# Cross-attention kernel: the last maximum moved a quarter earlier, the shift rows moved up behind a pair of scores, three shift copies on VectorE and one on ScalarE

## Chip, cores and metric

One core of a Trainium2 chip. The metric is the device time of one execution in microseconds (us), compared by the median of several executions.

## What is computed

Cross-attention of 32 batches with 16 heads of 8 columns: 56 queries per batch against 1500 context rows of 128 columns, then a small feed-forward block on the 1792 query rows.

```python
x = x + xattn(ctx, ctx, layernorm(x))
x = x + ffn(layernorm(x))

k = split_heads(key @ Wk + bk); v = split_heads(value @ Wv + bv); q = split_heads(query @ Wq + bq)
scores = einsum('bhqd,bhkd->bhqk', q, k) / sqrt(8.)
attn = softmax(scores, axis=-1)
x = einsum('bhqk,bhkd->bhqd', attn, v) @ Wo + bo
...
h = relu(x @ W1[1] + b1[1]); out = h @ W2[1] + b2[1]
```

The softmax subtracts the row's maximum, so all maxima of a batch are needed ahead of its first score.

## The kernel before

The work is a software pipeline over the batches, written out by hand per engine: `@block.tensor`, `@block.scalar`, `@block.vector`, `@block.gpsimd` and `@block.sync` each run a `step(b)` for every batch, and semaphores alone tie them together. In step b, batch b has its scores, exponentials and most of its attention products; batch b+1 has its V projection and its row maxima; batch b+2 has its context transposed and its K projected; batch b-1 has its last products, its sums inverted and its result stored. b runs from -1 to 31, so that 31 steps hold both scores of one batch and maxima of the next.

A step has four quarters ("slots", `SLOTS`, L74), each of six half tiles of scores (`SU`). Context columns come in 12 tiles of 125; `score(b, n)` (L469) makes half a tile in two matmuls of 224 columns (L480), and ScalarE's `exponent(b, n)` (L642) turns it into probabilities (L647). There are two banks of scores, so that score n waits for exponential n-2. After the first two scores of a quarter TensorE runs a burst of 48 small matmuls, `attend` for three tiles (L485, L495).

The maxima of the next batch are 24 matmuls of 500 columns, `score_max` (L449, L457), each followed by a `reduce_max` on VectorE (L823, L825). They use three banks in turn: maximum n waits until VectorE has reduced maximum n-3 (L456). `MX_COUNTS` (L85) says how many stand at which place (`MX_PLACES`, L84) of each quarter: 6, 7, 7 and 4. The places are score numbers, "sums" and "attend" (around the transposes of the sums, ahead of the burst), "early" (ahead of the quarter's middle products) and "late" (behind its last products).

When all 24 are reduced, VectorE's `split_shift` (L828) takes the maximum of maxima (L831), rounds it (L835) and forms the rest (L837). TensorE's `shift_rows` (L461, L464) turns these into rows in bank `X_BANK[0]`, two matmuls. Four shift copies (`shift_copy`, L201) then move the rows into `q_pack`, two on VectorE (L865) and two on ScalarE (L692). The first score of batch b+1 (`score` with n == 0, L471 to L476) waits for both engines' copies.

`products` (L526) places transposes, K projections and V projections: V in three groups of eight matmuls (L445), behind the third quarter (`V_AT`, L81), in the middle of the last quarter, and at its end. All three V groups use one bank (`V_UNIT`, L153); group u waits until ScalarE's `store_v` (L650, L656) has stored group u-1 (L440). `turn_sums` (L500, L504) transposes the sums of batch b-1 in the last quarter, `invert_sums` (L806) inverts and spreads them over a mask on VectorE (L809, L811), `spread_inverse` (L508, L512) brings them back through TensorE, and `store_attn` (L815) multiplies.

GpSimd copies packed queries (L324) once all scores of a batch are issued, and masks and splits; SyncE moves k_hi and k_lo into `k_pack` by DMA (L252), the second part once GpSimd has raised `k_pack_ready`, and loads the context (L235).

The order at the end of TensorE's step, where the change is made:

```python
                        if n == 4:
                            maxima(slot, "early")
                            products(slot, EARLY)
...
                    if slot == LAST and inside(b, -1):
                        spread_inverse(bm)
                    if slot == LAST and inside(b, 1):
                        shift_rows(b1_)
                    products(slot, LATE)
                    maxima(slot, "late")
```

Of the kernel before, what the change touches and what calls it, by code (L numbers as in the profile page):

```python
# [42 lines left out]
def xattn_ffn_kernel(nc, x, ctx, Wk, bk, Wv, bv, Wq, bq, Wo, bo, W1, b1, W2, b2, out):  # L43
# [32 lines left out]
    LAST = SLOTS - 1  # L76
# [5 lines left out]


    MX_PLACES = (1, "sums", "attend", 2, 3, "early", 4, 5, "late")  # L84
    MX_COUNTS = ((0, 0, 0, 1, 1, 1, 1, 1, 1), (1, 0, 1, 1, 1, 0, 1, 1, 1), (1, 0, 1, 1, 1, 1, 1, 1, 0),  # L85
                 (1, 1, 1, 1, 0, 0, 0, 0, 0))
    MX_FIRST = [sum(sum(c) for c in MX_COUNTS[:s]) for s in range(SLOTS + 1)]
    assert MX_FIRST[-1] == MX
    K_LO_AT = {(1, 5): 0, (2, 0): 1, (2, 5): 2}
    O_AT = {0: 0, 1: 1, 2: 2}  # L90
    PARTS = ((0, 2), (2, UN))

    with ExitStack() as es:
        def sb(name, shape, dt=F32):
# [84 lines left out]
        shift_rowed, shift_stored = sem("shift_rowed"), [sem("shift_stored0"), sem("shift_stored1")]  # L179
# [17 lines left out]
        def inside(b, d=0):  # L197

            return not isinstance(b.n, int) or 0 <= b.n + d < B
# [161 lines left out]
        def _(pe):  # L361
# [107 lines left out]
            def score(b, n):  # L469
                t, half = n // 2, n % 2  # L470
                if n == 0:  # L471
                    for stored in shift_stored:
                        pe.wait_ge(stored, 2 * (b.n + 1))
                    pe.wait_ge(q_copied, b.n + 1)
                    if not inside(b, -1):
                        pe.wait_ge(k_ones_made, 2)  # L476
                if inside(b, -1) or n >= 2:
                    pe.wait_ge(exped, 2 * KT * b.n + n - 1)
                for g in range(2):
                    last = mm(ps[0:KP, S_BANK[half], GC * g:GC * g + GC],  # L480
                              k_pack[:, b.par, 2 * half + g, KP * t:KP * t + KP],
                              q_pack[:, b.par, 2 * half + g], start=True, stop=True)
                last.then_inc(scored, 1)
# [32 lines left out]
            def step(b, in_first=lambda: None):  # L516
                bm, b1_, b2_ = b.plus(-1), b.plus(1), b.plus(2)

                def maxima(slot, place):
                    if inside(b, 1):  # L520
                        at = MX_PLACES.index(place)
                        first = MX_FIRST[slot] + sum(MX_COUNTS[slot][:at])
                        for n in range(first, first + MX_COUNTS[slot][at]):
                            score_max(b1_, n)

                def products(slot, when):  # L526
                    if inside(b, 2):
                        for u in T_AT.get((slot, when), ()):
                            transpose_ctx(b, b2_, u)
                        for u in K_AT.get((slot, when), ()):  # L530
                            project_k(b, b2_, u)
                    if inside(b, 1):
                        for u in V_AT.get((slot, when), ()):
                            project_v(b, b1_, u)

                for slot in range(SLOTS):
                    for n in range(SU):
                        if n == 2:
                            maxima(slot, "sums")
                            if slot == LAST and inside(b, -1):  # L540
                                if inside(b, 2):
                                    pe.wait_ge(k_lo_stored, UN * (b2_.n + 1))
                                turn_sums(bm)
                            maxima(slot, "attend")

                            for t in range(ST):
                                if slot == 0 and inside(b, -1):
                                    attend(bm, KT - ST + t)
                                elif slot and inside(b):
                                    attend(b, ST * (slot - 1) + t)  # L550
                        if n == 4:
                            maxima(slot, "early")
                            products(slot, EARLY)
                            if slot in O_AT and inside(b) and not inside(b, 1):
                                project_rows(O_AT[slot], OUT_BANK[O_AT[slot]])
                        if n in MX_PLACES:
                            maxima(slot, n)
                        if inside(b):
                            score(b, SU * slot + n)
                    if slot == LAST and inside(b, -1):  # L560
                        spread_inverse(bm)
                    if slot == LAST and inside(b, 1):
                        shift_rows(b1_)
                    products(slot, LATE)
                    maxima(slot, "late")
                    if slot == 1:
                        in_first()
# [54 lines left out]
        def _(act):  # L622
# [50 lines left out]
            def step(b, in_first=lambda slot: None):  # L673
                b1_, b2_ = b.plus(1), b.plus(2)
                def stores(slot, when):
                    if inside(b, 2):
                        for u in T_AT.get((slot, when), ()):
                            store_ctx_t(b, b2_, u)
                        for u in K_AT.get((slot, when), ()):
                            store_k_hi(b, b2_, u)  # L680
                    if inside(b, 1):
                        for u in V_AT.get((slot, when), ()):
                            store_v(b, b1_, u)

                for slot in range(SLOTS):
                    for n in range(SU):
                        if n == 4:
                            stores(slot, EARLY)
                        if slot == LAST and n == 5 and inside(b, 1):
                            act.wait_ge(shift_rowed, b1_.n + 1)  # L690
                            for c in (2, 3):
                                copy(*shift_copy(b1_, c)).then_inc(shift_stored[1], 1)  # L692
                        if inside(b):
                            exponent(b, SU * slot + n)
                    stores(slot, LATE)
                    in_first(slot)
# [50 lines left out]
        def _(dve):  # L747
# [98 lines left out]
            def step(b, in_first=lambda: None):  # L846
                bm, b1_, b2_ = b.plus(-1), b.plus(1), b.plus(2)
                for slot in range(SLOTS):
                    if slot == 0 and inside(b, -1):
                        store_acc(bm)  # L850
                    for n in range(MX_FIRST[slot], MX_FIRST[slot + 1]):
                        at = slot, n - MX_FIRST[slot]
                        if at in K_LO_AT and inside(b, 2):
                            store_k_lo(b2_, K_LO_AT[at])
                            if K_LO_AT[at] == 1:
                                in_first()
                        if at == (LAST, sum(MX_COUNTS[LAST][:3])) and inside(b, -1):
                            invert_sums(bm)
                        if inside(b, 1):
                            reduce_max(b1_, n)  # L860
                    if slot == LAST and inside(b, 1):
                        split_shift(b1_)
                        dve.wait_ge(shift_rowed, b1_.n + 1)
                        for n in (0, 1):
                            vec.tensor_copy(*shift_copy(b1_, n)).then_inc(shift_stored[0], 1)  # L865
                    if slot == LAST and inside(b, -1):
                        store_attn(bm)
# [72 lines left out]
```

## Time and profile before

| | |
|---|---|
| median of three runs | 839.0 us (837.13 to 839.0) |
| the profiled execution's own time | 842.82 us |
| its span, first to last instruction | 841.1 us |
| TensorE busy (matmuls) | 805.7 us, 96% of the span |
| VectorE busy | 667.9 us, 79% |
| ScalarE busy | 556.9 us, 66% |
| GpSimd busy | 434.9 us, 52% |
| mean granted TensorE clock | 0.992 of full speed |

Busy time of TensorE is a sum over matmuls whose ends the profiler models, so that neighbours overlap a little. Engines are called PE (TensorE matmuls), PEld (TensorE weight loads), DVE (VectorE), ACT (ScalarE), POOL (GpSimd) and SP (SyncE; SPq and POOLq are issues of their queues). In a timeline, a row has the start, the duration in us, the engine, the line of the code, the operation, what is written from what, the shape and how many like instructions in a row it merges; in brackets stands how long the engine stood idle before it, and who ended that.

### The profile page before, as it was taken

Reading aid. Unit: us, or ns where it says so; the run is one execution under the profiler, and the core shown is the slowest. Engines: PE = TensorE matmul, PEld = TensorE weight load, DVE = VectorE, ACT = ScalarE, POOL = GpSimd, SP = SyncE. Lnnn points to the kernel's source line nnn. Section 1 sums busy time; section 2 is a strip of 40 time slices with the busy share of each in tenths; the row PEclk is TensorE's granted clock in tenths of the full one; section 3 lists DMA queues with packets and bytes.
Section 4 is the critical chain, followed back from the end, with each engine's and each line's share of the span. In section 5 each row is a group of like instructions: output and inputs, shape, how many; then the busy total and the mean of one; then the engine's idle time right before and its main releaser. Section 6 shows DMA issues by size and latency. Waiting matters only on the chain.

```text
span 841.1 us, 29851 instructions
## 1 busy us (share of the span) xinstructions
PE 805.7 (96%) x10221; PEld 683.9 (81%) x10221; DVE 667.9 (79%) x1290; ACT 556.9 (66%) x1148; POOL 434.9 (52%) x692
## 2 busy tenths in 40 slices
PE   3689999999999999999999999999999999999988
PEld 2378888888888888888888888888888888888865
DVE  4777888787888887878888878787888887888854
ACT  2447676767676667676676777676767676767663
POOL 6754555654456566544565655445656644555000
PEclk9979999999999999999999999999999999999999
DMA  4655555555555655555555545655555555555101
GB/s 142 157 149 139 153 132 145 138 143 138 145 151 131 157 136 132 145 140 146 149 149 142 134 122 136 156 149 149 147 141 132 132 145 141 149 133 126 32 3 44
DMA packets 58719, 112.10 MB, mean 133 GB/s; under 512 B 19490, under 2 KB 42404, under 8 KB 58692
## 3 DMA queue, kind: packets, MB, share of 16 engines
q1 hardware_dynamic: 46404, 100.72, 46.2%
q0 software_dynamic: 12288, 11.03, 5.3%
q8 instruction: 16, 0.26, 0.1%
q14 instruction: 11, 0.09, 0.0%
HBM read 26.02 MB, written 0.92 MB: 32 GB/s over the span
## 4 chain that ended last, share of the span: by engine, by line
PE 92%; DVE 2%; DMA 2%; POOL 1%; ACT 1%; issue 1%; SPq 0%; POOLq 0%; ACTq 0%
PE ps L457 24%; PE ps L480 22%; PE ps L495 19%; PE ps L445 10%; PE ps L418 5%; PE ps L433 3%; PE ps L436 3%; PE ps L434 2%; DMA ctx_rows<-in_ctx_dram 1%; PE ps L592 1%; PE ps L504 1%; PE ps L600 1%; PE ps L464 1%; DVE mx L825 1%; PE ps L512 1%
## 5 line engine op out<-in xcount | busy, mean ns | idle before, releaser
L647 ACT ACTIVATE probs<-ps 125x448 f32<-125x448 f32 x768 | 383.2, 553 | 200.5 <-PE ps L480 198.8
L825 DVE TENSOR_REDUCE mx<-ps 112x1 f32<-112x500 f32 x768 | 475.0, 671 | 43.4 <-PE ps L457 38.3
L457 PE MATMUL ps<-k_pack,q_mx 96*112 96x500 f32 x768 | 322.8, 422 | 2.4 <-DVE mx L825 1.4
L480 PEld LDWEIGHTS ps<-q_pack,k_pack 128*125 128x125 f32 x1536 | 266.7, 188 | 45.4 <-issue 10.4
L480 PE MATMUL ps<-q_pack,k_pack 128*125 128x224 f32 x1536 | 294.1, 281 | 6.3 <-issue 2.2
L348 POOL DMA_DIRECT2D q_mx<-q_diag x384 | 189.1, 500 | 7.0 <-issue 6.3
L495 PE MATMUL ps<-probs,v_ext 125*32 125x112 f32 (+1 forms) x6144 | 173.7, 261 | 0.0
L457 PEld LDWEIGHTS ps<-k_pack,q_mx 96*112 96x112 f32 x768 | 136.3, 178 | 37.4 <-issue 15.0
L495 PEld LDWEIGHTS ps<-probs,v_ext 125*32 125x32 f32 (+1 forms) x6144 | 141.3, 104 | 26.3 <-issue 14.9
L324 POOL CAST q_pack<-q_mx 96x896 fp32r<-96x896 f32 x32 | 29.6, 926 | 199.0 <-PE ps L480 193.6
L312 POOL TENSOR_TENSOR c_lo<-ctx_t,c_hi 128x500 fp32r<-128x500 f32 x93 | 117.5, 1263 | 17.1 <-POOL c_hi L309 17.1
L309 POOL CAST c_hi<-ctx_t 128x500 fp32r<-128x500 f32 x93 | 55.7, 599 | 110.3 <-ACT ctx_t L662 100.0
L445 PE MATMUL ps<-wv_sb,ctx_t 128*125 128x128 f32 x768 | 103.6, 279 | 0.1
L445 PEld LDWEIGHTS ps<-wv_sb,ctx_t 128*125 128x125 f32 x768 | 93.5, 191 | 0.4 <-ACT v_ext L656 0.2
L670 ACT ACTIVATE k_hi<-ps,bk_sb 128x500 fp32r<-128x500 f32 x96 | 65.4, 681 | 26.1 <-PE ps L436 25.1
L843 DVE SCALAR_TENSOR_TENSOR k_lo<-ps,bk_sb,k_hi 128x500 fp32r<-128x500 f32 x96 | 70.5, 735 | 12.5 <-ACT k_hi L670 12.1
L656 ACT COPY v_ext<-ps 125x512 f32<-125x512 f32 x96 | 56.1, 584 | 13.5 <-PE ps L445 12.0
L662 ACT COPY ctx_t<-ps 128x500 f32<-128x500 f32 x96 | 53.3, 589 | 16.9 <-PE ps L418 13.3
L418 PE MATMUL ps<-ident,ctx_rows 125*128 125x125 f32 x384 | 53.0, 275 | 7.7 <-DMA ctx_rows<-in_ctx_dram 7.7
L418 PEld LDWEIGHTS ps<-ident,ctx_rows 125*128 125x128 f32 x384 | 44.8, 144 | 10.9 <-issue 8.4
L804 DVE COPY acc_sb<-ps 128x224 f32<-128x224 f32 x32 | 12.5, 392 | 46.0 <-PE ps L495 46.0
L865 DVE CAST q_pack<-ps 32x224 fp32r<-32x224 f32 x64 | 24.6, 385 | 29.3 <-PE ps L464 28.3
(86 smaller groups left out, 478.6 us busy)
## 6 DMA issues: line engine op xcount, KB each, us to landing
k_pack<-k_hi SPq DMA_DIRECT2D x256, 125.0 KB, 2.4
ctx_rows<-in_ctx_dram SPq DMA_DIRECT2D x32, 750.0 KB
k_pack<-k_lo SPq DMA_DIRECT2D x128, 125.0 KB, 2.4
k_pack<-k_hi SPq DMA_DIRECT2D x256, 62.5 KB, 2.0
q_mx<-q_diag POOLq DMA_DIRECT2D x384, 28.0 KB, 2.2
k_pack<-k_lo SPq DMA_DIRECT2D x128, 62.5 KB, 2.0
x_sb<-in_x_dram SPq DMA_DIRECT2D x1, 896.0 KB, 5.6
out_dram<-probs SPq DMA_DIRECT2D x3, 256.0 KB, 2.3
```

Of the source, the lines that this page charges most:

```text
L312: nc.gpsimd.tensor_tensor(c_lo[:, cols], ctx_t[:, b2_.par, cols], c_hi[:, cols].bitcast(F32), ALU.subtract).then_inc(c_lo_made, 1)
L348: pool.dma_start(q_mx[R * term:R * term + R, b2_.par, g].bitcast(F32), q_diag[R * g:R * g + R, part].rearrange("p i q -> p (i q)").bitcast ...
L418: last = nc.tensor.transpose(ps[:, bank, KP * s:KP * s + KP], ctx_rows[:, b2_.par, UT * u + s], ident[0:KP, 0:KP])
L445: last = mm(ps[0:KP, V_UNIT[u], D * s:D * s + D], ctx_t[:, b1_.par, KP * t:KP * t + KP], wv_sb[:], start=True, stop=True)
L457: mm(ps[0:PC, X_BANK[n % len(X_BANK)], 0:UC], q_mx[:, b1_.par, p // 2, PC * (p % 2):PC * (p % 2) + PC], k_pack[0:3 * R, b1_.par, p // 2, U ...
L480: last = mm(ps[0:KP, S_BANK[half], GC * g:GC * g + GC], k_pack[:, b.par, 2 * half + g, KP * t:KP * t + KP], q_pack[:, b.par, 2 * half + g] ...
L495: last = mm(ps[R * j:R * j + hi - lo, O_BANK, PC * i:PC * i + PC], v_ext[:, b.par, t, j, lo:hi], probs[0:KP, 2 * (t % RING) + j // 2, GC * ...
L647: nc.scalar.activation(probs[0:KP, 2 * (t % RING) + half], ps[0:KP, S_BANK[half], 0:HALF], ACT.Exp, scale=SCALE).then_inc(exped, 1)
L656: copy(dst, src).then_inc(v_stored, 1)
L670: nc.scalar.activation(k_hi[:, UC * u:UC * u + UC], ps[:, K_UNIT[u], 0:UC], ACT.Identity, bias=bk_sb[:]).then_inc(k_hi_stored, 1)
L825: vec.tensor_reduce(mx[:, n % PAIRS, n // PAIRS:n // PAIRS + 1], ps[0:PC, X_BANK[n % len(X_BANK)], 0:UC], AX.X, ALU.max).then_inc(max_redu ...
L843: vec.scalar_tensor_tensor(k_lo[:, cols], ps[:, K_UNIT[u], 0:UC], bk_sb[:], k_hi[:, cols].bitcast(F32), ALU.add, ALU.subtract).then_inc(k_ ...
```

## The change

It has four parts. The fourth maximum of the last quarter moves to the "late" place of the third quarter, behind its V products. The shift rows move from behind the last score and the spread of the inverse to the place ahead of the last quarter's middle V products, that is, behind the scores n = 2 and n = 3. VectorE inverts the sums behind `split_shift` and no longer ahead of the last reduction. VectorE makes shift copies 0, 1 and 2, ScalarE only copy 3, now ahead of the store of the middle V products; the waits of the first score count accordingly.

```diff
--- before.py
+++ after.py
@@ -82,13 +82,14 @@
 
 
     MX_PLACES = (1, "sums", "attend", 2, 3, "early", 4, 5, "late")
-    MX_COUNTS = ((0, 0, 0, 1, 1, 1, 1, 1, 1), (1, 0, 1, 1, 1, 0, 1, 1, 1), (1, 0, 1, 1, 1, 1, 1, 1, 0),
-                 (1, 1, 1, 1, 0, 0, 0, 0, 0))
+    MX_COUNTS = ((0, 0, 0, 1, 1, 1, 1, 1, 1), (1, 0, 1, 1, 1, 0, 1, 1, 1), (1, 0, 1, 1, 1, 1, 1, 1, 1),
+                 (1, 1, 1, 0, 0, 0, 0, 0, 0))
     MX_FIRST = [sum(sum(c) for c in MX_COUNTS[:s]) for s in range(SLOTS + 1)]
     assert MX_FIRST[-1] == MX
     K_LO_AT = {(1, 5): 0, (2, 0): 1, (2, 5): 2}
     O_AT = {0: 0, 1: 1, 2: 2}
     PARTS = ((0, 2), (2, UN))
+    SHIFT_PIECES = ((0, 1, 2), (3,))
 
     with ExitStack() as es:
         def sb(name, shape, dt=F32):
@@ -469,8 +470,8 @@
             def score(b, n):
                 t, half = n // 2, n % 2
                 if n == 0:
-                    for stored in shift_stored:
-                        pe.wait_ge(stored, 2 * (b.n + 1))
+                    for stored, pieces in zip(shift_stored, SHIFT_PIECES):
+                        pe.wait_ge(stored, len(pieces) * (b.n + 1))
                     pe.wait_ge(q_copied, b.n + 1)
                     if not inside(b, -1):
                         pe.wait_ge(k_ones_made, 2)
@@ -550,6 +551,8 @@
                                     attend(b, ST * (slot - 1) + t)
                         if n == 4:
                             maxima(slot, "early")
+                            if slot == LAST and inside(b, 1):
+                                shift_rows(b1_)
                             products(slot, EARLY)
                             if slot in O_AT and inside(b) and not inside(b, 1):
                                 project_rows(O_AT[slot], OUT_BANK[O_AT[slot]])
@@ -559,8 +562,6 @@
                             score(b, SU * slot + n)
                     if slot == LAST and inside(b, -1):
                         spread_inverse(bm)
-                    if slot == LAST and inside(b, 1):
-                        shift_rows(b1_)
                     products(slot, LATE)
                     maxima(slot, "late")
                     if slot == 1:
@@ -684,12 +685,12 @@
 
                 for slot in range(SLOTS):
                     for n in range(SU):
+                        if slot == LAST and n == 4 and inside(b, 1):
+                            act.wait_ge(shift_rowed, b1_.n + 1)
+                            for c in SHIFT_PIECES[1]:
+                                copy(*shift_copy(b1_, c)).then_inc(shift_stored[1], 1)
                         if n == 4:
                             stores(slot, EARLY)
-                        if slot == LAST and n == 5 and inside(b, 1):
-                            act.wait_ge(shift_rowed, b1_.n + 1)
-                            for c in (2, 3):
-                                copy(*shift_copy(b1_, c)).then_inc(shift_stored[1], 1)
                         if inside(b):
                             exponent(b, SU * slot + n)
                     stores(slot, LATE)
@@ -854,14 +855,15 @@
                             store_k_lo(b2_, K_LO_AT[at])
                             if K_LO_AT[at] == 1:
                                 in_first()
-                        if at == (LAST, sum(MX_COUNTS[LAST][:3])) and inside(b, -1):
-                            invert_sums(bm)
                         if inside(b, 1):
                             reduce_max(b1_, n)
                     if slot == LAST and inside(b, 1):
                         split_shift(b1_)
+                    if slot == LAST and inside(b, -1):
+                        invert_sums(bm)
+                    if slot == LAST and inside(b, 1):
                         dve.wait_ge(shift_rowed, b1_.n + 1)
-                        for n in (0, 1):
+                        for n in SHIFT_PIECES[0]:
                             vec.tensor_copy(*shift_copy(b1_, n)).then_inc(shift_stored[0], 1)
                     if slot == LAST and inside(b, -1):
                         store_attn(bm)
```

## Rows read from the trace of the kernel before

**Rows 1.** The page: busy us (share of the span) and instructions of each engine.

```profile
PE 805.7 (96%) x10221; PEld 683.9 (81%) x10221; DVE 667.9 (79%) x1290; ACT 556.9 (66%) x1148; POOL 434.9 (52%) x692
```

**Rows 2.** Line L464, shift rows: count, ns min/median/max, first and last start us.

```profile
L464 PE MATMUL ps<-ident_r,shift x64: 221/287/463, 52.0 to 797.3; 112*128 112x112 f32 x64
```

**Rows 3.** TensorE's timeline, last quarter of one step: start us, us.

```profile
409.98 0.48 PE L457 MATMUL ps<-k_pack,q_mx 96*112 96x500 f32 x1
410.40 1.36 PE L495 MATMUL ps<-probs,v_ext 125*32 125x112 f32 x48
411.68 0.48 PE L457 MATMUL ps<-k_pack,q_mx 96*112 96x500 f32 x1
412.01 0.59 PE L480 MATMUL ps<-q_pack,k_pack 128*125 128x224 f32 x4
412.44 1.04 PE L445 MATMUL ps<-wv_sb,ctx_t 128*125 128x128 f32 x8
413.24 0.77 PE L480 MATMUL ps<-q_pack,k_pack 128*125 128x224 f32 x4
...
413.97 0.41 PE L464 MATMUL ps<-ident_r,shift 112*128 112x112 f32 x2
414.22 1.10 PE L445 MATMUL ps<-wv_sb,ctx_t 128*125 128x128 f32 x8
415.47 0.91 PE L480 MATMUL ps<-q_pack,k_pack 128*125 128x224 f32 x4 [0.15 <-issue]
416.30 1.36 PE L495 MATMUL ps<-probs,v_ext 125*32 125x112 f32 x48
```

**Rows 4.** TensorE's timeline in the last batch, which has no maxima.

```profile
800.88 0.70 PE L480 MATMUL ps<-q_pack,k_pack 128*125 128x224 f32 x4
801.41 1.06 PE L399 MATMUL ps<-wo_sb,attn 128*128 128x128 f32 x8
802.23 0.68 PE L480 MATMUL ps<-q_pack,k_pack 128*125 128x224 f32 x4
```

**Rows 5.** VectorE's timeline in the same quarter as rows 3.

```profile
408.68 3.01 DVE L825 TENSOR_REDUCE mx<-ps 112x1 f32<-112x500 f32 x5
...
412.21 0.68 DVE L825 TENSOR_REDUCE mx<-ps 112x1 f32<-112x500 f32 x1
412.92 0.18 DVE L831 TENSOR_REDUCE neg_max<-mx 112x8 f32<-112x24 f32 x1
...
413.34 0.17 DVE L837 TENSOR_TENSOR shift<-neg_max,shift 112x8 fp32r<-112x8 f32 x1
414.42 0.80 DVE L865 CAST q_pack<-ps 32x224 fp32r<-32x224 f32 x2 [0.90 <-PE ps L464]
```

**Rows 6.** ScalarE's timeline in the same quarter.

```profile
412.50 0.98 ACT L647 ACTIVATE probs<-ps 125x448 f32<-125x448 f32 x2 [1.95 <-PE ps L480]
413.52 0.59 ACT L656 COPY v_ext<-ps 125x512 f32<-125x512 f32 x1
...
414.57 0.70 ACT L692 CAST q_pack<-ps 32x224 fp32r<-32x224 f32 x2
415.30 0.55 ACT L647 ACTIVATE probs<-ps 125x448 f32<-125x448 f32 x1
```

**Rows 7.** The chain of waits in the same quarter: start us, us, what.

```profile
409.25 0.23 PE ps L457
```

**Rows 8.** The timeline of TensorE's weight loads, where the last V group starts.

```profile
414.17 0.30 PEld L445 LDWEIGHTS ps<-wv_sb,ctx_t 128*125 128x125 f32 x2
```

**Rows 9.** The timeline of SyncE's issues and GpSimd, one step.

```profile
406.68 1.16 SPq L252 DMA_DIRECT2D k_pack<-k_hi  x2
...
414.52 0.93 POOL L324 CAST q_pack<-q_mx 96x896 fp32r<-96x896 f32 x1 [6.52 <-PE ps L480]
...
422.12 0.27 SPq L235 DMA_DIRECT2D ctx_rows<-in_ctx_dram  x1
```

**Rows 10.** Line L445, V matmuls: for whom their engine sat idle, us, times.

```profile
  ACT v_ext L656: 0.2, 1
```

## The prediction

> **What bounds the kernel now.** The page comes first: TensorE is busy for 805.7 of 841.1 us [rows 1]. Part of that is modelled ends, so the question is where in a step it stands still. The shift rows' line gives the period: 64 matmuls, two per batch, so 31 intervals from 52.0 to 797.3, 24.04 us each [rows 2]. The steps of the loop are alike, and one of them, around 414 us, is read closely, TensorE's timeline first [rows 3]. What the reader is to see there is the step boundary. The last eight V matmuls end at 415.32. Behind the eight V matmuls before them, which end at 413.48, scores start at 413.24, which is 0.24 ahead of the modelled end. So the next batch's scores could start at 415.08, but they start at 415.47. Their group then lasts 0.91, where an unhindered group of four behind eight such matmuls lasts 0.68 [rows 4]. Together that is 0.39 + 0.23 = **0.62 us lost per step**, 18.6 us over 30 steps: the most that this place can give.
>
> VectorE's and ScalarE's timelines say who is late [rows 5, 6]. The shift copies run on VectorE from 414.42 to 415.22 and on ScalarE from 414.57 to 415.27; the first scores wait for both pairs. ScalarE's two copies also push its last exponential of the batch to 415.30 to 415.85, for which the second score waits. All of them follow the shift rows, which start at 413.97 and were not late for their data: the split that they need ends at 413.51. They are late because they stand behind V matmuls, scores and the spread of the inverse.
>
> **The change, part by part.** All times are in this step, in which nothing moves up to the end of its last k_lo.
>
> *VectorE's chain.* Reductions 19 to 23 of the step (counted from 1) start at 408.68 and end at 411.69: one per (3.01 - 0.67) / 4 = 0.585. Reduction 24 could start at 408.68 + 5 x 0.585 = 411.60, but the inversion of the sums stands in front and it starts at 412.21: 0.61. With the inversion behind the split it starts at 411.60 if its matmul is done. From its start to the split's end it is 413.51 - 412.21 = 1.30, so the split ends at 412.90, 0.61 earlier. In this, the maximum of maxima waits out reduction 24 (412.21 + 0.68, then 412.92), while a reduction follows another after 0.585. The Trainium skill ("VectorE: DVE Perf Modes", section "The DRAIN you can't avoid") says that a semaphore between VectorE operations costs nothing extra; by it the split would end some 0.13 earlier and the sum would be about 842. The row shows the dearer case, and the sum goes by the row.
>
> *The moved maximum.* It adds no matmul. But each maximum has one of three banks and waits for the reduction three before its own. Before, the third one of the last quarter starts at 409.98, right behind reduction 20's end (408.68 + 0.585 + 0.67 = 409.93, and 0.05 for the release) [rows 3, 5]. Now one more (0.23 each [rows 7]) has been issued ahead of that place, and the one there needs reduction 21, which ends at 410.52. So it starts at 410.57 where its natural place is 410.21, and the 48 matmuls of the burst, 0.42 behind it, start at 410.99 in place of 410.40. Of these 0.59, 0.23 is the moved matmul and 0.36 is new waiting. The result is there at 411.05, in time for reduction 24 at 411.60.
>
> *Shift rows behind the two halves.* The burst's successor starts 1.28 behind its start, at 412.27. It was the fourth maximum (0.33 until the scores); now it is the four score matmuls, which take 0.53 behind a burst [rows 4]. So shift rows could start at 412.80. They wait for the split at 412.90 + 0.05 = 412.95: a **new wait of 0.15**, with the middle eight V matmuls, two scores, the spread and all else of TensorE queued behind it. How long the rows hold TensorE when their weight load comes after a wait is not shown; unhindered they take 0.25 (413.97 to 414.22), and their whole modelled group takes 0.41. As neither row is nearer I take the middle, 0.33, and keep both ends. So the V matmuls start at 413.28 in place of 412.44, **0.84 later**, and end at 414.32.
>
> *What this delays.* All V products use one bank, so the last eight wait until ScalarE has stored the middle eight. Before, that store runs from 413.52, 0.04 behind the matmuls, to 414.11, and the last eight's weight load starts at 414.17 [rows 6, 8]. So they were already released by it, and the shift rows stood in time that TensorE would mostly have waited anyway. Now the shift rows are paid in full in front, and the store runs from 414.36 to 414.95. From its end to the last V matmul's end it is 415.32 - 414.11 = 1.21: 416.16. Scores start 0.24 ahead, at 415.92. Unhindered, their group lasts 0.68, and the next burst starts 0.08 ahead of its end (416.38 and 416.30), at 416.52. Before it started at 416.30: **+0.22 us per step**.
>
> *What is covered.* VectorE inverts the sums (0.61) and then makes three copies (0.40 each) from about 413.6 to 414.8. ScalarE's two exponentials of the halves run from 412.86 (0.49 behind the scores' start, and 0.10 for the burst in front) to 413.84, its one copy until 414.20, and it then waits for the V matmuls until 414.36: 0.16 to spare, beyond which every hundredth counts. Its last two exponentials (0.98) end by 414.95 + 0.98 = 415.93, ahead of the second score, some 0.3 behind 415.92. So no copy ends a wait any more; if that cover went, the boundary's 0.62 would come back. The batch's last scores are done some 0.75 later, which releases GpSimd's copy at 414.52 and then SyncE's second half of k_pack. GpSimd had stood idle for 6.52 in front of it, and SyncE's last issue of the step, at 422.12, lies 8 us ahead of the next step's first (406.68 + 24.04) [rows 9]. These queues get no new instructions, and I cost them at nothing. The wait counts, the copies' new split and their places in the code add no work.
>
> **Sum.** Of the 31 steps that have the change, the last has no k_lo and is unlike this one, so I count 30: 30 x 0.22 = 6.6 us on the profiled execution's 842.8 us. That execution lies 3.8 above the median of 839.0; from the median it gives 845.6, rounded to **845.5**. With 0.25 and 0.41 for the rows it is 843.2 and 848.0; another 0.1 in the releases on either side gives 840 to 851.
>
> **Rivals.** *The gap simply closes (faster).* If the last V matmuls did not wait for the store, TensorE would run on: middle scores at 414.08, the last V matmuls 0.73 later as from 413.24 to the shift rows at 413.97, less the 0.09 that those scores lost to ScalarE (0.77 against 0.68): 414.72. Then 0.80 to scores, 415.52, and the burst at 416.12, 0.18 ahead of before: 5.4 us less. With exponentials taking part of that back I price it at **835.5**. It decides from the point at which the middle store ends ahead of 414.7, a quarter of a microsecond before the end that I work out. For it: over the whole span only one wait of V matmuls for that store is booked, 0.2 us [rows 10]. Against it: the weight load at 414.17, 0.06 behind the store's end. The Trainium skill ("Perfetto Trace Analysis", section "Optimization Strategy") would have one find the gaps of the most contended engine and make what blocks them start sooner, and that is this rival; the trace so far shows the gap, and also who would be late next.
>
> *Nothing to measure.* With the rows at 0.25 and 0.1 less in the releases behind split and store, +0.22 shrinks to 0.04 per step: 840.
>
> *More is lost.* ScalarE's copy stands in front of the store of V and of an exponential. If the shift rows came over 0.16 later than worked out, that engine would hold the store too; 0.2 per step more makes 851.5.
>
> A difference under 0.3% (2.5 us) is taken as none that a measurement of this kernel can tell.
>
> **How the numbers follow.** Forecast, slower: 0.58, its own range 842 to 850. More is lost: 0.06. Nothing to measure: 0.15. The gap closes: 0.21, from 833 to 836.5. For the forecast speaks that the chain from reduction 19 to the burst hangs together by measured distances; for the faster side, that the result is a small difference of larger terms. That gives faster 0.21, same 0.15, slower 0.64. A range from 835.5 to 850 leaves out about half of the faster case and the worst one.
>
> **What would show it.** Right: shift rows start some 0.05 behind the split's end, with a wait; the last maximum of the last quarter starts 0.05 behind a reduction; the last V matmuls' weight load starts behind the store's end; scores follow V matmuls at the boundary without a gap; the mean period is 24.15 to 24.35. Wrong: shift rows that do not wait, V matmuls that follow the spread at once, or a period under 24.0.

## The result

The changed kernel takes 851.8 us (median of four executions, 850.5 to 852.9), where the kernel before takes 838.6: a ratio of 1.0153, 95% interval 1.0126 to 1.018, **13 us slower**. Measured again on another chip it is 852.3 against 837.6, 1.0159 (1.0136 to 1.0182). The direction was forecast, the size not: 845.5 was predicted, and the range ended at 850.

The profiled executions differ by less: spans of 848.8 and 841.1, 7.7 us, close to the 6.6 of the forecast. That is the first thing to explain.

The step first. This is TensorE's timeline in the last quarter and at the boundary of one step of the changed kernel; its lines are numbered one higher than those of before. The step's last k_lo starts at 411.97 where it started at 408.02 in [rows 3, 5, 6], so 3.95 is to be taken off for a comparison.

```profile
413.35 0.48 PE L458 MATMUL ps<-k_pack,q_mx 96*112 96x500 f32 x1
...
413.93 0.48 PE L458 MATMUL ps<-k_pack,q_mx 96*112 96x500 f32 x1
...
414.52 0.48 PE L458 MATMUL ps<-k_pack,q_mx 96*112 96x500 f32 x1
414.92 1.36 PE L496 MATMUL ps<-probs,v_ext 125*32 125x112 f32 x48
416.21 0.69 PE L481 MATMUL ps<-q_pack,k_pack 128*125 128x224 f32 x4
416.91 0.43 PE L465 MATMUL ps<-ident_r,shift 112*128 112x112 f32 x2
417.18 1.09 PE L446 MATMUL ps<-wv_sb,ctx_t 128*125 128x128 f32 x8
...
418.94 1.14 PE L446 MATMUL ps<-wv_sb,ctx_t 128*125 128x128 f32 x8
419.84 0.68 PE L481 MATMUL ps<-q_pack,k_pack 128*125 128x224 f32 x4
420.44 1.36 PE L496 MATMUL ps<-probs,v_ext 125*32 125x112 f32 x48
```

VectorE's and ScalarE's timelines there:

```profile
412.62 3.60 DVE L826 TENSOR_REDUCE mx<-ps 112x1 f32<-112x500 f32 x6
416.25 0.18 DVE L832 TENSOR_REDUCE neg_max<-mx 112x8 f32<-112x24 f32 x1
...
416.68 0.17 DVE L838 TENSOR_TENSOR shift<-neg_max,shift 112x8 fp32r<-112x8 f32 x1
...
417.46 1.23 DVE L867 CAST q_pack<-ps 32x224 fp32r<-32x224 f32 x3
```

```profile
417.80 0.34 ACT L691 CAST q_pack<-ps 32x224 fp32r<-32x224 f32 x1
418.30 0.58 ACT L657 COPY v_ext<-ps 125x512 f32<-125x512 f32 x1 [0.16 <-PE ps L446]
```

The reader sees three maxima spread out, each started when a reduction has ended (413.35, 413.93, 414.52), a burst at 414.92, shift rows that start at 416.91 right behind the split's end (416.68 + 0.17 = 416.85), and last V matmuls at 418.94 behind the end of the store (418.30 + 0.58 = 418.88). At the boundary the scores (419.84) follow the V matmuls at once and last 0.68, in place of the 0.91 of [rows 3]. Less 3.95, the forecast links are:

| | forecast | measured |
|---|---|---|
| burst of the last quarter | 410.99 | 410.97 |
| split ends | 412.90 | 412.90 |
| shift rows start | 412.95 | 412.96 |
| middle V matmuls start | 413.28 | 413.23 |
| their store | 414.36 to 414.95 | 414.35 to 414.93 |
| boundary's scores start | 415.92 | 415.89 |
| next burst starts | 416.52 | 416.49 |

That next burst started at 416.30 before, so this step is 0.19 longer; the mean over 29 steps follows below. For whom the V matmuls' engine sat idle, over the whole span (us, times; a row of the V matmuls' line):

```profile
  ACT v_ext L657: 10.0, 34
```

That was 0.2, once [rows 10].

Where the other 6 us went is seen when the span is cut at the shift rows (their starts in the traces, us). c_before and c_after are the two kernels, profiled again on one chip:

| | before | c_before | after | c_after |
|---|---|---|---|---|
| first shift rows start | 51.95 | 51.71 | 50.20 | 52.18 |
| first interval | 24.65 | 22.49 | 25.84 | 26.76 |
| mean of the next 29 | 24.09 | 24.12 | 24.34 | 24.34 |
| last interval | 21.90 | 21.89 | 21.72 | 21.71 |
| from there to the span's end | 43.90 | 42.20 | 45.02 | 45.03 |
| span | 841.1 | 837.6 | 848.8 | 851.5 |
| mean granted clock | 0.992 | 0.998 | 0.992 | 0.990 |

c_after less c_before is 13.9: 29 steps make 6.5 (0.22 each), the first interval 4.3 and the tail 2.8; the first start adds 0.5 and the last interval takes 0.2 off. Of the tail, 1.1 is only the mark: the shift rows stand some 1.0 earlier in a step of the changed kernel (412.96 against 413.97), and without a slow stretch its tail is 43.3 (f_first_old below) against 42.2. That 1.1 belongs to the first step, which so costs 5.9 (4.3 + 0.5 + 1.1), and 1.7 is left for the tail. Both show in the granted clock. Here is the first step's end, TensorE's timeline of c_after and then of c_before, and below each the row of the view by stretches from 51.0 to 61.2 (us, busy time per engine, granted clock as PEclk, DMA share, GB/s):

```profile
52.18 0.68 PE L465 MATMUL ps<-ident_r,shift 112*128 112x112 f32 x2 [1.91 <-DVE shift L838]
52.65 2.02 PE L446 MATMUL ps<-wv_sb,ctx_t 128*125 128x128 f32 x8
55.35 2.07 PE L446 MATMUL ps<-wv_sb,ctx_t 128*125 128x128 f32 x8 [0.67 <-ACT v_ext L657]
```

```profile
51.00:61.20 10.20, 8.35 (x34) 7.41 (x35) 4.17 (x10) 3.48 (x7) 1.96 (x3) 0.50 0.56 133
```

```profile
49.64 1.04 PE L445 MATMUL ps<-wv_sb,ctx_t 128*125 128x128 f32 x8
51.71 0.43 PE L464 MATMUL ps<-ident_r,shift 112*128 112x112 f32 x2 [1.03 <-DVE shift L837]
51.98 1.09 PE L445 MATMUL ps<-wv_sb,ctx_t 128*125 128x128 f32 x8
```

```profile
51.00:61.20 10.20, 9.26 (x102) 7.96 (x103) 7.20 (x16) 7.34 (x17) 6.18 (x8) 1.00 0.53 124
```

In step -1 there are no scores to fill waits. In c_before TensorE has V matmuls while it waits for the split, and stands idle for 1.03 ahead of the shift rows; the clock stays at 2.4 GHz. In c_after the V matmuls stand behind that wait: TensorE is idle for 1.91, then for 0.67 until ScalarE has stored the middle group. From 51.0, within the first of these two pauses (50.27 to 52.18), the granted clock is 0.50 (1.2 GHz) for 10.2 us, and eight V matmuls last 2.0 where they last 1.1. The Trainium skill ("TensorE: Matmul & The Clock Gate", section "What's actually happening") describes a gate with these two levels that activity releases; the rows agree, with the numbers given.

The first profile of the kernel before had the slow stretch too: TensorE waited 2.27 ahead of its first shift rows, the first interval is 24.65, and the matmuls at the boundary of step -1 are as slow as those above. Nearly all of its timed executions were without: c_before's eleven have mean clocks from 0.996 to 1.000, and of the 50 of the kernel before that were timed beside the experiments, five took 842.2 to 844.3 at 0.988 to 0.994. All nine of the changed kernel have 0.990 or 0.992.

### The profile page after: what moved, and what is told of

Same layout as the page of the kernel before. It is cut to its first block, busy times and chain, and to the rows that moved or that the text cites. A ratio compares the mean times of both kernels' runs of the same rounds, so it can differ in the third digit from the quotient of the medians.

```text
span 848.8 us, 29837 instructions
## 1 busy us (share of the span) xinstructions
PE 817.1 (96%) x10221; PEld 685.7 (81%) x10221; DVE 678.0 (80%) x1322; ACT 550.3 (65%) x1116; POOL 434.6 (51%) x692
## 4 chain that ended last, share of the span: by engine, by line
PE 92%; ACT 3%; DVE 3%; DMA 1%; issue 1%; SPq 0%
PE ps L458 24%; PE ps L496 19%; PE ps L481 19%; PE ps L446 11%; PE ps L419 5%; PE ps L434 2%; PE ps L435 2%; PE ps L437 2%; ACT v_ext L657 2%; PE ps L465 2%; DVE mx L826 2%; DMA ctx_rows<-in_ctx_dram 1%; PE ps L593 1%; PE ps L505 1%; PE ps L601 1%; DVE probs L768 1%
## 5 line engine op out<-in xcount | busy, mean ns | idle before, releaser
L826 DVE TENSOR_REDUCE mx<-ps 112x1 f32<-112x500 f32 x768 | 472.0, 672 | 43.3 <-PE ps L458 38.1
L458 PE MATMUL ps<-k_pack,q_mx 96*112 96x500 f32 x768 | 328.0, 428 | 3.2 <-DVE mx L826 2.1
L481 PEld LDWEIGHTS ps<-q_pack,k_pack 128*125 128x125 f32 x1536 | 260.8, 188 | 36.4 <-issue 6.3
L481 PE MATMUL ps<-q_pack,k_pack 128*125 128x224 f32 x1536 | 284.8, 278 | 1.7 <-ACT probs L648 1.7
L446 PE MATMUL ps<-wv_sb,ctx_t 128*125 128x128 f32 x768 | 105.6, 281 | 2.4 <-ACT v_ext L657 0.9
L867 DVE CAST q_pack<-ps 32x224 fp32r<-32x224 f32 x96 | 37.1, 387 | 4.0 <-PE ps L465 1.0
```

The lines of the kernel that those rows point to most:

```text
L446: last = mm(ps[0:KP, V_UNIT[u], D * s:D * s + D], ctx_t[:, b1_.par, KP * t:KP * t + KP], wv_sb[:], start=True, stop=True)
L458: mm(ps[0:PC, X_BANK[n % len(X_BANK)], 0:UC], q_mx[:, b1_.par, p // 2, PC * (p % 2):PC * (p % 2) + PC], k_pack[0:3 * R, b1_.par, p // 2, U ...
L481: last = mm(ps[0:KP, S_BANK[half], GC * g:GC * g + GC], k_pack[:, b.par, 2 * half + g, KP * t:KP * t + KP], q_pack[:, b.par, 2 * half + g] ...
L826: vec.tensor_reduce(mx[:, n % PAIRS, n // PAIRS:n // PAIRS + 1], ps[0:PC, X_BANK[n % len(X_BANK)], 0:UC], AX.X, ALU.max).then_inc(max_redu ...
```

## The experiments

Ratios are to the kernel before on the same chip; periods are means of the 29 intervals of the table.

**Control: c_before**, no edit.

> The kernel before, unchanged, as a control. The forecast was +6.6 us, the measured difference of medians is +13.1, but the two profiled executions differ by only 7.7 (spans 848.8 and 841.1), about 0.25 per step. Theory (steps): the change costs some 0.25 us in each of 30 steps, and the other 5 us lie in how single executions of one kernel scatter, from chip to chip or between an execution that is profiled and one that is only timed; then this control's own executions scatter by 3 to 5 us. Rival (outside the steps): all executions of the kernel before agree within 2 us and the extra 5 us are real, somewhere that the profiled steps do not show. Ratio to itself 1.000 for both.

837.95 against 837.57, ratio 0.9991 (0.9969 to 1.0012). Its own executions lie from 836.4 to 840.0. So 842.8, the profiled execution that the forecast summed from, was not a usual one, and the excess of the timed executions is real: theory and rival each held in part, since the steps cost what the profile shows and the rest lies outside them.

**c_after**, no edit.

> The changed kernel, unchanged, on the same chip as its control. Theory (steps): 7 to 8 us over the kernel before when both are taken on one chip and both as executions of one kind, period 24.34 against 24.09. Rival (outside the steps): 13 us again, with the period of both as it was.

Ratio 1.0159, period 24.34 against 24.12 on the same chip. The steps cost as the profile showed, and the time is 14 us all the same: the rival on the time, the theory on the period. It led to the table and the clock above.

**e_bank: the last V group in a bank of its own.**

```diff
-        T_UNIT, K_UNIT, V_UNIT = (A_BANK, B_BANK, A_BANK), (B_BANK, A_BANK, B_BANK), 3 * (A_BANK,)
+        T_UNIT, K_UNIT, V_UNIT = (A_BANK, B_BANK, A_BANK), (B_BANK, A_BANK, B_BANK), (A_BANK, A_BANK, X_BANK[1])
...
-                if u:
+                if u == 1:
                     pe.wait_ge(v_stored, UN * b1_.n + u)
...
+                if n == 1 and inside(b1_, -1):
+                    pe.wait_ge(v_stored, UN * b1_.n)
```

> The changed kernel, but the last V group goes to the second of the three banks of the maxima, so that it does not wait for the store of the middle group. Theory (the V bank's hand-over is what turns the gain into a loss): the last V matmuls start some 0.25 to 0.35 earlier in the step, scores follow at once, and the step gets 0.3 shorter: 0.05 to 0.15 under the kernel before, 9 us under the changed one, that is about 835 where the kernel before is 838.6. Rival (the maxima's waits and the shift rows' wait of 0.5 us are the loss, the hand-over is a by-product): the wait only moves to the scores, which then wait for ScalarE's exponentials, and the step stays within 0.1 of 24.34.

841.56, ratio 1.0059 (1.0037 to 1.0081). TensorE's timeline:

```profile
411.92 0.36 PE L515 MATMUL ps<-ident,inv_mask 112*128 112x112 f32 x2
412.12 1.05 PE L446 MATMUL ps<-wv_sb,ctx_t 128*125 128x128 f32 x8
412.92 0.77 PE L483 MATMUL ps<-q_pack,k_pack 128*125 128x224 f32 x4
413.62 1.36 PE L498 MATMUL ps<-probs,v_ext 125*32 125x112 f32 x48
```

The last V matmuls follow the spread at once (412.12) and the period falls to 24.13, by 0.21: without the hand-over of the bank nearly all of the step's loss is gone. But not 0.3, and the burst at 413.62 is no earlier in the step than it was in the kernel before (8.26 behind the start of the last k_lo, and 8.28 before). The boundary's group lasts 0.77, not 0.68. A part of the rival's account is right: scores then wait for exponentials. The time missed 835 also because the clock fell in places: the tail had a slow stretch (44.8), and the timed executions have mean clocks of 0.986 to 0.998.

**e_behind_v: shift rows behind the middle V matmuls.**

```diff
                             maxima(slot, "early")
+                            products(slot, EARLY)
                             if slot == LAST and inside(b, 1):
                                 shift_rows(b1_)
-                            products(slot, EARLY)
...
+                        if n == 4:
+                            stores(slot, EARLY)
                         if slot == LAST and n == 4 and inside(b, 1):
...
-                        if n == 4:
-                            stores(slot, EARLY)
```

> The changed kernel, but the shift rows stand behind the middle V matmuls and not ahead of them, with ScalarE's copy behind the store of that group. Theory (hand-over): the middle V matmuls start 0.4 earlier, at once behind the two halves, the store and the last V group follow 0.4 earlier, and the step is 0.3 to 0.45 shorter than the changed kernel's, limited then by three copies on VectorE that end just ahead of the first scores: 0.1 to 0.2 under the kernel before, 833 to 836. Rival (the maxima's waits are the loss): as the burst still starts 0.58 later, not more than 0.15 of the step comes back, and the kernel stays 3 us or more slower than before.

841.57, ratio 1.0047 (1.0027 to 1.0066), period 24.13, so 0.2 and not 0.3 to 0.45. TensorE's and then ScalarE's timeline:

```profile
411.00 0.41 PE L465 MATMUL ps<-ident_r,shift 112*128 112x112 f32 x2
...
411.93 1.13 PE L446 MATMUL ps<-wv_sb,ctx_t 128*125 128x128 f32 x8
412.85 0.91 PE L481 MATMUL ps<-q_pack,k_pack 128*125 128x224 f32 x4
```

```profile
410.25 0.98 ACT L648 ACTIVATE probs<-ps 125x448 f32<-125x448 f32 x2 [2.17 <-PE ps L481]
411.28 0.59 ACT L657 COPY v_ext<-ps 125x512 f32<-125x512 f32 x1
411.89 0.34 ACT L693 CAST q_pack<-ps 32x224 fp32r<-32x224 f32 x1
412.25 0.98 ACT L648 ACTIVATE probs<-ps 125x448 f32<-125x448 f32 x2
```

Shift rows wait for nothing (411.00), the last V matmuls start at 411.93, and yet the boundary's group lasts 0.91. ScalarE is busy without a pause from 410.25 to 413.23 with two exponentials, the store, the copy and two exponentials, and the second score waits for the last of them. This chain starts with the two halves behind the burst, which the moved maximum has put 0.58 later. That e_bank ends at 24.13 for the same reason is an argument so far; h_copies4 below tests it.

**f_first_old: the first step alone in the order of before.**

```diff
-                            if slot == LAST and inside(b, 1):
+                            if slot == LAST and inside(b, 1) and inside(b):
                                 shift_rows(b1_)
...
+                    if slot == LAST and inside(b, 1) and not inside(b):
+                        shift_rows(b1_)
                     products(slot, LATE)
```

ScalarE's copy is ordered likewise.

> The changed kernel, but its first step (b = -1, which has no scores) keeps the order of before: shift rows behind the middle V matmuls, ScalarE's copy behind the store. Theory (clock): the excess over the 0.23 to 0.25 per step is a stretch at half of the TensorE clock at 51 us, which the changed kernel has in both profiles, because TensorE there waits for the split and, right behind eight V matmuls, again for the store; without that second pause the stretch at half clock goes, the first interval between shift rows falls from 26 to 26.8 back to 22.5, and the time falls by 3.5 to 4.5 us, from 852.3 to about 848. Rival (steps): the first step adds no more than any other, and the time falls by under 0.5 us.

846.59, ratio 1.0099 (1.0084 to 1.0115): 0.6% or 5 us of the changed kernel's excess are gone, a little more than expected, by an edit to one of 33 steps. TensorE's timeline:

```profile
50.87 0.43 PE L465 MATMUL ps<-ident_r,shift 112*128 112x112 f32 x2 [1.03 <-DVE shift L844]
51.14 1.09 PE L446 MATMUL ps<-wv_sb,ctx_t 128*125 128x128 f32 x8
```

The V matmuls behind the shift rows last 1.09 at the full clock, the first interval is 22.00, the period stays 24.34. The tail is 43.3, without a slow stretch, so 1.7 of the 7.7 us between this profile and c_after's (843.8 against 851.5) lie there.

**f_first_new: the kernel before with its first step alone changed.**

```diff
+                            if slot == LAST and inside(b, 1) and not inside(b):
+                                shift_rows(b1_)
                             products(slot, EARLY)
...
-                    if slot == LAST and inside(b, 1):
+                    if slot == LAST and inside(b, 1) and inside(b):
                         shift_rows(b1_)
```

> The kernel before, but in its first step (b = -1) alone the shift rows stand ahead of the middle V matmuls. Theory (clock): the stretch at half clock appears around 51 us in all executions, the first interval grows from 22.5 to 25 or 26, and the time grows by 3 to 4.5 us with a step of 24.10 as before. Rival (steps): less than 0.5 us, one step's share.

844.55, ratio 1.007 (1.0055 to 1.0084), 6 us, more than expected; period 24.10. In its profile 5.0 of them lie in the first interval (27.54 against c_before's 22.49) and 1.7 in a tail with a slow stretch (43.9 against 42.2). TensorE's timeline:

```profile
51.51 0.68 PE L464 MATMUL ps<-ident_r,shift 112*128 112x112 f32 x2 [1.91 <-DVE shift L839]
51.98 2.02 PE L445 MATMUL ps<-wv_sb,ctx_t 128*125 128x128 f32 x8
54.68 2.07 PE L445 MATMUL ps<-wv_sb,ctx_t 128*125 128x128 f32 x8 [0.68 <-ACT v_ext L658]
```

The two pauses and the matmuls of 2.0 us are those of c_after. Taken out of one kernel and put into the other, the same place of the first shift rows moves the time by 5 and 6 us, about 5 without the tail: the term is shown.

**g_max_back: the maximum back behind the burst.**

```diff
-    MX_COUNTS = ((0, 0, 0, 1, 1, 1, 1, 1, 1), (1, 0, 1, 1, 1, 0, 1, 1, 1), (1, 0, 1, 1, 1, 1, 1, 1, 1),
-                 (1, 1, 1, 0, 0, 0, 0, 0, 0))
+    MX_COUNTS = ((0, 0, 0, 1, 1, 1, 1, 1, 1), (1, 0, 1, 1, 1, 0, 1, 1, 1), (1, 0, 1, 1, 1, 1, 1, 1, 0),
+                 (1, 1, 1, 1, 0, 0, 0, 0, 0))
```

> The changed kernel with the moved maximum put back behind the burst of the last quarter. Theory (hand-over; the moved maximum is what lets the shift rows stand where they stand): reduction 24 again waits for its matmul, the split ends 0.6 later, shift rows wait about 1.0 instead of 0.06 to 0.15, and the step grows by 0.5 to 0.6 against the changed kernel: period 24.85 to 24.95, about 869. Rival (the three maxima that wait for reductions, 0.36, are the loss): those waits go, the burst starts 0.58 earlier, and the step is no longer than the changed kernel's, at best that of before.

868.34, ratio 1.0362 (1.0345 to 1.0379), period 24.95, as the theory had it. TensorE, and the last reduction on VectorE:

```profile
424.11 0.48 PE L458 MATMUL ps<-k_pack,q_mx 96*112 96x500 f32 x1
...
426.00 0.43 PE L465 MATMUL ps<-ident_r,shift 112*128 112x112 f32 x2 [0.97 <-DVE shift L838]
```

```profile
424.63 0.68 DVE L826 TENSOR_REDUCE mx<-ps 112x1 f32<-112x500 f32 x1 [0.52 <-PE ps L458]
```

Reduction 24 sat idle for 0.52 until its matmul, and shift rows waited 0.97. With this maximum behind the burst, the moved inversion of the sums gains nothing: reduction 24 starts 0.52 behind its matmul here (424.11 to 424.63), and 0.53 behind it in the kernel before (411.68 to 412.21 [rows 3, 5]), where the inversion stood in that wait.

**n_behind_v: the kernel before, with the shift rows moved behind the middle V matmuls, and three copies on VectorE.**

```diff
                             products(slot, EARLY)
+                            if slot == LAST and inside(b, 1):
+                                shift_rows(b1_)
...
-                    if slot == LAST and inside(b, 1):
-                        shift_rows(b1_)
...
-                            for c in (2, 3):
+                            for c in SHIFT_PIECES[1]:
```

VectorE makes copies 0, 1 and 2, and ScalarE makes copy 3 behind the store.

> The kernel before (four maxima in the last quarter, inversion ahead of the last reduction) with the shift rows alone moved, behind the middle V matmuls, and three copies on VectorE and one on ScalarE behind the store. Theory: shift rows wait about 0.3 for the split (413.51 in the step of the trace of before), the middle V group and its store are where they were, so that the last V group waits for nothing, ScalarE's last exponential ends 0.4 earlier, and the first scores follow the V matmuls: 0.25 to 0.35 off each step, period 23.75 to 23.85, about 828 to 830 against 837.6. Rival (ScalarE's chain of two exponentials, store, copy and two exponentials sets the boundary, whatever the place of the shift rows): period 24.0 to 24.1 and no difference, as in the two kernels with 24.12 so far.

831.85, ratio 0.9938 (0.9914 to 0.9961), period 23.87, just above the 23.75 to 23.85 expected: **0.6% faster than the kernel before**. TensorE's timeline:

```profile
407.13 1.04 PE L446 MATMUL ps<-wv_sb,ctx_t 128*125 128x128 f32 x8
408.26 0.43 PE L465 MATMUL ps<-ident_r,shift 112*128 112x112 f32 x2
...
409.21 1.05 PE L446 MATMUL ps<-wv_sb,ctx_t 128*125 128x128 f32 x8
410.08 0.69 PE L481 MATMUL ps<-q_pack,k_pack 128*125 128x224 f32 x4
410.71 1.36 PE L496 MATMUL ps<-probs,v_ext 125*32 125x112 f32 x48
```

Shift rows wait, since the V matmuls of 1.04 end at 408.17 and the next could have started at 407.93; but this wait of 0.3 stands behind the V matmuls whose store is needed, not in front. The last V matmuls (409.21) follow unhindered, and the scores (410.08, group 0.69) start 0.07 behind the 410.01 that these V matmuls would allow. From e_behind_v this kernel differs only by the place of one maximum and of the inversion: 23.87 against 24.13, so in this order those two parts of the change cost 0.26 a step. What the third copy on VectorE adds was not tested by itself.

**h_copies4: e_bank, with ScalarE freed.**

```diff
-    SHIFT_PIECES = ((0, 1, 2), (3,))
+    SHIFT_PIECES = ((0, 1, 2, 3),)
...
-                        if n == 4:
+                        if n == 4 and slot != LAST:
                             stores(slot, EARLY)
...
+                    if slot == LAST:
+                        stores(slot, EARLY)
                     stores(slot, LATE)
```

> The changed kernel with the last V group in its own bank, and in the last quarter ScalarE freed: all four shift copies on VectorE, the store of the middle V group behind the batch's last exponential. Theory (with the bank alone the step of 24.13 is set by ScalarE's chain of two exponentials, store, copy and two exponentials, which starts 0.6 late with the burst): that chain ends 0.3 or more earlier, the scores at the boundary follow unhindered, and the step gets 0.1 to 0.15 shorter, period 23.98 to 24.03, 3 to 4 us under the kernel with the bank alone at the same granted clock. Rival (TensorE's own order, with the waits of maxima and shift rows of 0.5, sets 24.13): no more than 0.05 per step.

838.19, ratio 0.9991 (0.9972 to 1.001), period 23.98, 0.15 under e_bank: ScalarE's chain was what held 24.13. TensorE's timeline at the boundary:

```profile
412.66 1.05 PE L446 MATMUL ps<-wv_sb,ctx_t 128*125 128x128 f32 x8
413.47 0.67 PE L483 MATMUL ps<-q_pack,k_pack 128*125 128x224 f32 x4
414.07 1.36 PE L498 MATMUL ps<-probs,v_ext 125*32 125x112 f32 x48
```

Group and burst follow unhindered. The step is now 0.14 shorter than that of the kernel before (24.12), but the time is the same: in the profile the slow stretches take it back (first interval 24.45, tail 44.4), and the executions have mean clocks of 0.988 to 0.998.

**n_score4: shift rows of n_behind_v between the last two scores** (in step -1, which has no scores, they stay behind the middle V matmuls).

```diff
                             score(b, SU * slot + n)
+                            if slot == LAST and n == 4 and inside(b, 1):
+                                shift_rows(b1_)
```

> The faster kernel found so far (the kernel before with the shift rows alone behind the middle V matmuls, three copies and one), with the shift rows one pair of matmuls later, between the last two scores, so that their wait of 0.3 for the split is filled. Theory (the three copies on VectorE end just ahead of the first scores, at 409.95 where these start at 410.08 in the profile): the wait goes from the shift rows but comes back at the first scores, and the step gains at most 0.08: period 23.80 to 23.88, 829 to 832. Rival (TensorE's own order sets the step): the 0.2 is gained whole, period 23.67, 825 to 826.

831.48, ratio 0.9914 (0.9893 to 0.9935), period 23.88: no change to n_behind_v in the steps, 0.9% under the kernel before. TensorE, and the copies on VectorE:

```profile
407.88 0.43 PE L465 MATMUL ps<-ident_r,shift 112*128 112x112 f32 x2
...
408.62 1.05 PE L446 MATMUL ps<-wv_sb,ctx_t 128*125 128x128 f32 x8
409.70 0.69 PE L481 MATMUL ps<-q_pack,k_pack 128*125 128x224 f32 x4
```

```profile
408.35 1.22 DVE L868 CAST q_pack<-ps 32x224 fp32r<-32x224 f32 x3 [0.52 <-PE ps L465]
```

The wait is filled, but the last V matmuls at 408.62 would let scores start at 409.42, and they start at 409.70, behind the copies' end at 409.57. Counted from the start of the step's last k_lo (402.34 here, 402.72 in n_behind_v), the copies end after 7.23 and the scores start after 7.36 in both kernels. So VectorE's chain, down to its three copies, looks like the bound of both; no run tests it.

## Why the prediction was right or wrong

*The step* was right in place and size: links within 0.05 us, +0.22 forecast, +0.22 to +0.25 measured in the mean (+0.19 in this step). The new wait of the burst's maximum, the shift rows' wait, the store as the releaser of the last V matmuls, the boundary's gap closed and outweighed: all show. The row chosen for the split held too: six reductions from 412.62 last 3.60, and the maximum of maxima waits them out (416.25). By the Trainium skill's sentence on semaphores ("VectorE: DVE Perf Modes", "The DRAIN you can't avoid") it would start some 0.12 earlier, at 416.13 (an estimate: 412.62 + 6 x 0.585); the row decides. *The middle of 0.25 and 0.41* for the shift rows, 0.33, was 0.06 too dear: they held TensorE for 0.27 (416.91 to 417.18).

*What failed is the sum.* "Of the 31 steps that have the change, the last has no k_lo and is unlike this one, so I count 30": 32 steps have shift rows, one pair for each batch [rows 2], and step -1, which has them and V matmuls but no scores, was not priced at all. There the same edit lengthens TensorE's pause ahead of the shift rows from 1.03 to 1.91 and adds one of 0.67, the granted clock falls to 1.2 GHz, and the kernel pays about 5 us (f_first_old, f_first_new), nearly as much as in all other steps together (6.5). The slow stretch of 1.7 in the tail was not in the sum either. *The reference* hid it: "That execution lies 3.8 above the median". I took this for a constant offset. It was the same kind of slow stretch, present in the profiled execution of before, in its first step (24.65 against 22.49) and its tail (43.9 against 42.2), and absent from nearly all timed ones. The trace showed it: the interval of 24.65 at the start was not compared with the others. That the two profiled spans differ by 7.7, close to the forecast, is luck: both hold these stretches.

*The rivals.* "The gap simply closes" named the deciding point correctly, the store of the middle V group; but its price was too good. With that wait gone the step only comes back to 24.13, since ScalarE's exponentials take over, and only with those freed too does it fall below the kernel before, to 23.98. "More is lost" gave the right time by a wrong cause: ScalarE's copy ended at 418.14, ahead of the end of the V matmuls that the store had to wait for (417.18 + 1.09 = 418.27).

*Open.* A stretch of 3.4 us at half clock some 18.8 us ahead of the end appears in the first profile of before, in both profiles of the changed kernel and in four others, not in c_before, f_first_old, g_max_back, n_behind_v and n_score4, although the code there is the same. It costs 1.7 us (45.0 against 43.3 in the tail of the changed kernel with and without it). What decides it was not found. Nor was it followed up why steps alternate between 24.29 and 24.39.

## What to carry to other kernels

An operation that waits should stand behind the work whose result others need, not ahead of it: in the changed kernel the same two shift rows cost 0.2 us per step more ahead of eight matmuls than behind them (24.34 against 24.13). When a gap is closed, follow the freed work to the next shared bank and the next engine's list before counting the gain. Price the first and last passes of a pipeline on their own, as they lack the work that hides waits, and check whether the profiled execution is like the timed ones before a difference is added to it.

## What the runs showed of the hardware

TensorE's pause ahead of the first shift rows, in step -1, has three lengths in the twelve profiles. With 1.03 the granted clock stayed at 1.00 (c_before, e_behind_v, f_first_old, n_behind_v, n_score4). With 2.27, in the first profile of before, it fell to 0.50. With 1.91 it fell in five (both profiles of the changed kernel, f_first_new, g_max_back, h_copies4), for 6.8 to 10.2 us, and stayed at 1.00 in e_bank. The shift rows of before, e_bank and h_copies4 (0.43 at full clock, 0.68 where it has fallen):

```profile
51.95 0.68 PE L464 MATMUL ps<-ident_r,shift 112*128 112x112 f32 x2 [2.27 <-DVE shift L837]
```

```profile
49.96 0.43 PE L467 MATMUL ps<-ident_r,shift 112*128 112x112 f32 x2 [1.91 <-DVE shift L840]
```

```profile
50.82 0.68 PE L467 MATMUL ps<-ident_r,shift 112*128 112x112 f32 x2 [1.91 <-DVE shift L838]
```

In c_after, f_first_new, h_copies4 and before the clock fell within this pause; in the first profile of the changed kernel and in g_max_back it fell only in the second one, of 0.68, for the store. So neither the length of the pause nor the second pause decides alone, and what does was not found. One edit to one step so moved the whole by about 5 us.
